# Moving the attribute multiply from GpSimd to VectorE, the scores to ScalarE and the residual to TensorE, with three buffers in the first pass

## The diff under test

In the first stage the stored rows, the keys' feature maps and the values get three buffers instead of two, and the rows are stored one turn earlier. ScalarE copies the scores out of PSUM, which VectorE did; VectorE multiplies the attributes right before it sums them, which GpSimd did. Before the experts, ScalarE multiplies the self rows by `have`, and TensorE adds these and the normalized rows in PSUM by two products with the identity; VectorE's next instruction reads them there.

```diff
+FB = 3
+PB = 3
...
-n_xT, f_s = [w(k, [128, 2, GROUP]) for k in (2, 3, 0, 1)], [w(10 + k, [R, 2, D]) for k in range(2)]
+n_xT, f_s = [w(k, [128, 2, GROUP]) for k in (2, 3, 0, 1)], [w(k, [R, 2, D]) for k in (10, 11, 14)]
...
-                if g > 3:
-                    func_out(g - 4)
+                if g > 2:
+                    func_out(g - 3)
...
-            def attr_times(c):
-
-                h = c % ATTRS
-                pool.wait_ge(s(f"third_in{h}"), 32 * (c // ATTRS + 1))
-                pool.tensor_tensor(attr_s[:, h], attr_s[:, h], awe[:, None, :].to_broadcast([R, CHUNK, ED]),
-                                   ALU.mult).then_inc(s("attr_mul"), 1)
-
-            for c in range(GROUPS):
-                attr_times(c)
...
+            def residual(g):
+                k = g % CBUF
+                freed(pe, s("c_r"), 2 * (g - 1))
+                pe.wait_ge(s(f"group_in{k}"), 32 * GIN[k] + 96 * (g // CBUF + 1))
+                to = pr_(2 + 2 * (g % 2))
+                mm(to, ident[0:R, 0:R], c_xn[k], True, False)
+                pe.wait_ge(s("c_have"), 2 * g + 2)
+                mm(to, ident[0:R, 0:R], c_self[k], False, True).then_inc(s("c_gnn"), 1)
...
             for i in range(GROUPS + 4):
+                if i < GROUPS:
+                    residual(i)
                 if 0 <= i - 2 < GROUPS:
                     norm_turn(i - 2)
...
             def func_copy(g, j):
                 act.wait_ge(s("func"), 2 * g + j + 1)
                 if j == 0:
-                    freed(act, s(f"f_out{g % 2}"), 32 * (g // 2))
-                act.activation(f_s[g % 2][:, j], bank[...][0:R, 0:D],
+                    freed(act, s(f"f_out{g % FB}"), 32 * (g // FB))
+                act.activation(f_s[g % FB][:, j], bank[...][0:R, 0:D],
                                ACT.Copy).then_inc(s("f_done"), 1)
+                act.activation(sc[:, :, 2 * g + j], bank[...][0:R, D:D + 2],
+                               ACT.Copy).then_inc(s("scored"), 1)
...
-                freed(act, s("p1_sum"), 2 * (g - 2) + j + 1)
+                freed(act, s("p1_sum"), 2 * (g - PB) + j + 1)
...
+            def have_self(g):
+                k = g % CBUF
+                act.wait_ge(s("have"), 1)
+                act.wait_ge(s(f"group_in{k}"), 32 * GIN[k] + 96 * (g // CBUF + 1))
+                for j in range(2):
+                    act.activation(c_self[k][:, j], c_self[k][:, j], ACT.Copy,
+                                   scale=have[:, 2 * g + j:2 * g + j + 1]).then_inc(s("c_have"), 1)
...
             def p1_edges(c):
+                h = c % ATTRS
+                v.wait_ge(s(f"third_in{h}"), 32 * (c // ATTRS + 1))
+                v.tensor_tensor(attr_s[:, h], attr_s[:, h], awe[:, None, :].to_broadcast([R, CHUNK, ED]),
+                                ALU.mult).then_inc(s("attr_mul"), 1)
                 v.wait_ge(s("attr_mul"), c + 1)
                 v.tensor_reduce(ew_n[:, c * CHUNK:(c + 1) * CHUNK], attr_s[:, c % ATTRS], AX.X,
                                 ALU.add).then_inc(s("attr_used"), 1)
...
-            def keep_scores(g):
-
-                for j in range(2):
-                    v.wait_ge(s("f_done"), 2 * g + j + 1)
-                    v.tensor_copy(sc[:, :, 2 * g + j], bank[...][0:R, D:D + 2]
-                                  ).then_inc(s("scored"), 1)
...
-            def residual(g):
-
-                k = g % CBUF
-                v.wait_ge(s(f"group_in{k}"), 32 * GIN[k] + 96 * (g // CBUF + 1))
-                for j in range(2):
-                    ins = v.scalar_tensor_tensor(c_self[k][:, j], c_self[k][:, j], have[:, 2 * g + j:2 * g + j + 1],
-                                                 c_xn[k][:, j], ALU.mult, ALU.add)
-                o.did(ins)
-
             def rows(g):
 
                 k = g % 2
-                o.settle()
+                v.wait_ge(s("c_gnn"), g + 1)
+                if g == 0:
+                    o.settle()
                 for j in range(2):
                     v.scalar_tensor_tensor(c_x1[k][:, j], accv[:, 2 * g + j, 0:D], rden[:, 2 * g + j:2 * g + j + 1],
-                                           c_self[g % CBUF][:, j], ALU.mult, ALU.add).then_inc(s("c_r"), 1)
+                                           pr_(2 + 2 * k)[:, j], ALU.mult, ALU.add).then_inc(s("c_r"), 1)
```

More of the change, by code:

```diff
@@ L59 @@
 XB = 4
+FB = 3
+PB = 3
+FOUT = [(GROUPS + FB - 1 - k) // FB for k in range(FB)]
 TOUT = [(GROUPS + XB - 1 - k) // XB for k in range(XB)]
@@ L186, in build @@
         p_phi = [acc[:, after_ew + (1 + k) * 2 * D:after_ew + (2 + k) * 2 * D].rearrange("p (j n) -> p j n", j=2)
-                 for k in range(2)]
+                 for k in range(PB)]
         tabs = sb("tabs", [QS, 8, CS])
@@ L218, in build @@
         bk_p, ones_p = sb("bk_p", [PART, PART + 1, D], BF16), sb("ones_p", [PART, 128], BF16)
+        p_v3 = sb("p_v3", [R, 2, 258])
         p_v = [[spare[0:R, (2 * k + j) * 258:(2 * k + j + 1) * 258].rearrange("p (c n) -> p c n", c=2) for j in range(2)]
-               for k in range(2)]
+               for k in range(2)] + [[p_v3[:, j, :].rearrange("p (c n) -> p c n", c=2) for j in range(2)]]
         l_self = sb("l_self", [R, 2, D])[:]
@@ L224, in build @@
         away, sel = w(6, [R, HS, JS * HIS], 4), w(10, [R, HS, JS * HIS], 4)
-        s1_t = w(14, [R, HIS])
+        s1_t = sb("s1_t", [R, HIS])[:]
         blocks_oh = w(14, [QS, CS, BLOCKS])
@@ L386, in func_out @@
                 sp.wait_ge(s("f_done"), 2 * g + 2)
-                load_rows(f"f_out{g % 2}", rows_of(func_rows, g), f_s[g % 2])
+                load_rows(f"f_out{g % FB}", rows_of(func_rows, g), f_s[g % FB])
             def third_in(q):
@@ L414, in _ @@
                 third_in(q)
-            for g in range(GROUPS - 4, GROUPS):
+            for g in range(GROUPS - 3, GROUPS):
                 func_out(g)
@@ L573, in _ @@
                                             s_.rearrange("(t e) -> t e", e=2 * R), at).then_inc(s("sd_in"), 16)
-            pool.wait_ge(s("w_in"), 16 * LOADS_EARLY)
-            def attr_times(c):
-                h = c % ATTRS
-                pool.wait_ge(s(f"third_in{h}"), 32 * (c // ATTRS + 1))
-                pool.tensor_tensor(attr_s[:, h], attr_s[:, h], awe[:, None, :].to_broadcast([R, CHUNK, ED]),
-                                   ALU.mult).then_inc(s("attr_mul"), 1)
-            for c in range(GROUPS):
-                attr_times(c)
             pool.wait_ge(s("a_done"), 6)
@@ L615, in _ @@
             pool.wait_ge(s("lr_used"), QS)
-            for k in range(2):
-                pool.wait_ge(s(f"f_out{k}"), 32 * ((GROUPS + 1 - k) // 2))
+            for k in range(FB):
+                pool.wait_ge(s(f"f_out{k}"), 32 * FOUT[k])
             pool.memset(ring[:, :, D:D + 1], 1.0).then_inc(s("ring_ones"), 1)
@@ L729, in kv_sum @@
                 for c in range(2):
-                    last = mm(bank[7][:, c * 129:(c + 1) * 129], p_phi[g % 2][:, j, c * 128:(c + 1) * 128],
-                              p_v[g % 2][j][:, c, :], False, False, skip_group_check=True)
+                    last = mm(bank[7][:, c * 129:(c + 1) * 129], p_phi[g % PB][:, j, c * 128:(c + 1) * 128],
+                              p_v[g % PB][j][:, c, :], False, False, skip_group_check=True)
                 last.then_inc(s("p1_sum"), 1)
@@ L741, in index_columns @@
                 last.then_inc(s("a_ps"), 1)
-            pe.wait_ge(s("v_ones"), 4)
+            pe.wait_ge(s("v_ones"), 2 * PB)
             mm(bank[7][:, 0:258], zeros[:, 0:128], zeros[:, 0:258], True, False, skip_group_check=True)
@@ L1026, in _ @@
             pe.wait_ge(s("wexp_in"), 16 * LOADS_LATE)
+            pe.wait_ge(s("c_r"), 2 * GROUPS)
             pe.wait_ge(s("c_xT"), GROUPS)
@@ L1067, in func_copy @@
                 if j == 0:
-                    freed(act, s(f"f_out{g % 2}"), 32 * (g // 2))
-                act.activation(f_s[g % 2][:, j], bank[ROTATION[SLOT["func", g, j] % len(ROTATION)]][0:R, 0:D],
+                    freed(act, s(f"f_out{g % FB}"), 32 * (g // FB))
+                act.activation(f_s[g % FB][:, j], bank[ROTATION[SLOT["func", g, j] % len(ROTATION)]][0:R, 0:D],
                                ACT.Copy).then_inc(s("f_done"), 1)
+                act.activation(sc[:, :, 2 * g + j], bank[ROTATION[SLOT["func", g, j] % len(ROTATION)]][0:R, D:D + 2],
+                               ACT.Copy).then_inc(s("scored"), 1)
             def kv_parts(g, j):
@@ L1076, in kv_parts @@
                 act.activation(p_exp[:, j], kv[:, 0:D], ACT.Exp).then_inc(s("p1_exp"), 1)
-                freed(act, s("p1_sum"), 2 * (g - 2) + j + 1)
-                act.activation(p_v[g % 2][j][:, :, 0:128], kv[:, D:2 * D].rearrange("p (c n) -> p c n", c=2),
+                freed(act, s("p1_sum"), 2 * (g - PB) + j + 1)
+                act.activation(p_v[g % PB][j][:, :, 0:128], kv[:, D:2 * D].rearrange("p (c n) -> p c n", c=2),
                                ACT.Copy).then_inc(s("p1_v"), 1)
@@ L1081, in kv_parts @@
```

(22 more changed lines are left out.)

## The computation

```python
xn = _layernorm(x, axis=-1)
x = x + gnn(xn, edge_attr_64, node_vec1, src, dst, ...) + mix(xn[None], ...)[0]
x = x + ffn(_layernorm(x, axis=-1)[None], ...)[0]

def gnn(h, w, snorm_n, edge_src, edge_dst, W_self, W_func, W_att):
    h_s = h @ W_self.T
    z = h @ W_func.T
    concat_z = jnp.concatenate([z[edge_src], z[edge_dst], w], axis=-1)
    e = leaky_relu(concat_z @ W_att.T, negative_slope=0.01)[:, 0]
    m = segment_max(e, edge_dst, num_segments=N)
    e_exp = jnp.exp(e - m[edge_dst])
    denom = segment_sum(e_exp, edge_dst, num_segments=N)
    alpha = e_exp / denom[edge_dst]
    agg = segment_sum(alpha[:, None] * z[edge_src], edge_dst, num_segments=N)
    h_new = h_s + agg
    deg = segment_sum(jnp.ones_like(e), edge_dst, num_segments=N)
    h_new = relu(jnp.where(deg[:, None] > 0, h_new, h))
    return h + h_new
```

## The kernel as it stood

| | us |
|---|---|
| time, median of 3 runs | 2531.12 (2519.26 to 2531.68) |
| profiled execution: time, span | 2527.76, 2526.0 |
| busy in the span: PE, DVE, ACT, POOL | 1893.9, 1576.0, 613.6, 1634.5 |
| first stage, 37 to 262 us, busy: PE, DVE, ACT, POOL | 179.01, 185.27, 74.67, 116.39 |
| one attribute multiply on GpSimd (L583), mean of 25 | 4.647 |
| last stage before the experts: starts of two residuals, one group apart (L1736) | 1988.15, 1993.26 |
| experts, 2106 to 2526 us, busy: PE, DVE, ACT, POOL | 368.43, 163.34, 144.68, 180.01 |

### Profiler output for the unedited kernel

How to read it: one execution, slowest core, us unless ns; L and a number is a source line. 1 busy time by engine, 2 the same in 40 slices (tenths; PEclk the granted TensorE clock), 3 DMA queues, 4 the chain that set the end, 5 groups by cost and what they waited for, 6 DMA issues and landing times.

```text
span 2526.0 us, 38681 instructions
## 1 busy us (share of the span) xinstructions
PE 1893.9 (75%) x10886; PEld 1529.8 (61%) x10886; DVE 1576.0 (62%) x3747; ACT 613.6 (24%) x2638; POOL 1634.5 (65%) x1242
## 2 busy tenths in 40 slices
PE   3888677747887788777777877777774557999992
PEld 2454466636765666556566665665653446888882
DVE  5878399977776566656666665666645873226263
ACT  1333288811111111111111111111100223433330
POOL 5554255588888878888888888888881077316064
PEclk8899855568998888988988898888986557999996
DMA  6786688734445544444554444445456455437373
GB/s 157 214 245 189 209 292 293 254 99 119 131 123 135 140 127 123 126 123 122 132 144 127 123 127 122 123 125 152 122 125 189 121 165 147 136 107 200 99 191 95
DMA packets 317204, 384.72 MB, mean 152 GB/s; under 512 B 120296, under 2 KB 270542, under 8 KB 313996
## 3 DMA queue, kind: packets, MB, share of 16 engines
q1 hardware_dynamic: 175745, 240.35, 30.8%
q0 software_dynamic: 141376, 143.43, 23.2%
HBM read 291.32 MB, written 91.11 MB: 151 GB/s over the span
## 4 chain that ended last, share of the span: by engine, by line
PE 34%; POOL 21%; issue 8%; DVE 7%; DMA 5%; ACT 1%; DVEq 1%; SPq 0%; ACTq 0%; POOLq 0%
PE bank L672 32%; POOL wexp L627 20%; DMA wexp<-func_rows,a_src 4%; PE bank L992 1%; POOL g_all L659 1%; PE bank L933 1%; DVEq L1513 1%; DVE acc L1763 1%; DVE onehot L1673 1%; DVE acc L1685 0%; DVE work L1523 0%; DVE work L1521 0%; DVE g_all L1736 0%; SPq L345 0%; DVE work L1531 0%
## 5 line engine op out<-in xcount | busy, mean ns | idle before, releaser
L627 POOL DMA_INDIRECT wexp<-func_rows,a_src x900 | 1124.9, 1250 | 273.9 <-issue 260.9
L672 PE MATMUL bank<-wexp,onehot 125*125 125x257 f32 x1800 | 543.1, 455 | 275.0 <-DMA wexp<-func_rows,a_src 174.6
L672 PEld LDWEIGHTS bank<-wexp,onehot 125*125 125x125 f32 x1800 | 391.7, 227 | 406.1 <-issue 299.2
L1685 DVE TENSOR_TENSOR acc<-bank,acc 125x257 f32 x450 | 190.8, 424 | 417.4 <-PE bank L672 388.7
L1673 DVE TENSOR_SCALAR onehot<-iota_r,a_rel,a_hi 125x125 f32<-125x125 f32 x900 | 290.8, 397 | 0.1
L659 POOL DMA_INDIRECT g_all<-y_d,work x100 | 127.1, 1271 | 219.8 <-DMA y_d<-g_all 118.6
L672 PE MATMUL bank<-g_all 128*128 128x256 f32 x1040 | 238.1, 382 | 9.0 <-DVE g_all L1905 4.6
L672 PEld LDWEIGHTS bank<-g_all 128*128 128x128 f32 x1040 | 193.8, 191 | 35.0 <-issue 7.7
L649 POOL DMA_INDIRECT sorted_d<-acc,work x100 | 122.1, 1221 | 142.9 <-DVEq L1853 109.5
L672 PE MATMUL bank<-work,w_s 128*128 128x250 f32 x800 | 188.4, 377 | 27.8 <-ACT work L1136 27.1
L672 PE MATMUL bank<-s_p,wexp 125*128 125x50 bf16 (+1 forms) x3600 | 144.3, 203 | 69.6 <-DVE wexp L1476 67.2
(11 more groups left out here) (272 smaller groups left out, 2671.1 us busy)
## 6 DMA issues: line engine op xcount, KB each, us to landing
wexp<-lr_d SPq DMA_DIRECT2D x75, 750.0 KB
wexp<-in_attr SPq DMA_DIRECT2D x25, 896.0 KB
g_all<-sorted_d SPq DMA_DIRECT2D x65, 256.0 KB
y_d<-g_all SPq DMA_DIRECT2D x65, 256.0 KB, 2.2
wexp<-func_rows,a_src POOLq DMA_INDIRECT x900, 4.0
sorted_d<-spare SPq DMA_DIRECT2D x48, 256.0 KB, 5.2
sorted_d<-spare SPq DMA_DIRECT2D x24, 384.0 KB, 4.7
work<-xn_rows SPq DMA_DIRECT2D x38, 224.0 KB
```

What stands on the lines that cost most here:

```text
L627: pool.indirect_dma_start(ring[:, 2 * z + k, 0:D], None, func_rows, bass.IndirectOffsetOnAxis(ap=a_src[:, n // CS, j:j + 1], axis=0)).then ...
L672: return pe.matmul(o, l, r, start=first, stop=last_, **kw)
L1685: v.tensor_tensor(to, bank[3 + z % 2][0:R, 0:D + 1], to, ALU.add).then_inc(s("summed"), 1)
```

## Measured

Change in run time: -2.6%.

The changed kernel takes 2461.8 us (2460.16 to 2463.27, 4 runs) against 2528.9 us, a ratio of 0.9741 with a 95% interval of 0.9713 to 0.9769: 67 us less. The forecast of 2497 us (2466 to 2526) had the direction and about half of the size.

The account below looks back on a forecast made before the run. VectorE was taken to bound the first stage while GpSimd multiplies beside it, and its residual to cost time before the experts. The terms summed to 2531 - 15 - 19 = 2497 us, between 2466 and 2526.

Parts of the forecast that it names:

- the first stage at 15 us: First stage, 37 to 262 us: VectorE needs about 7 us a group plus index work, some 210 us instead of 225.
- The scores were priced at 0.2 us of VectorE's time: First stage: the change takes 0.2 us of score copies a group from VectorE, beside the normalizations' 2.0 us under GpSimd's multiply.
- TensorE standing 5.94 us behind VectorE: First stage: while GpSimd multiplied, TensorE stood 5.94 us behind VectorE and went on at half its earlier rate.
- GpSimd's hold on VectorE: First stage: beside GpSimd's multiplies a pair of normalizations takes 8.06 us instead of 0.70; about 2.0 us a group goes away.
- Third buffers and earlier store: First stage: three buffers and the earlier store end ScalarE's waits for the stored rows; no separate size given.
- The stage before the experts: Before the experts: VectorE loses the residual, 0.87 us of a 5.1 us group, 22 us over 25 groups; counted as 19.
- The step most at risk: Before the experts: denser work brings TensorE to 2.4 GHz for most of the stage; 3.6 us a group then hides.
- The rival: Before the experts: TensorE's clock stays at 1.2 GHz, 7.2 us a group, 52 us more, 2568 us; slower given 0.10.

## Afterwards

### Why the prediction was too small

**The main cause.** The change gains 67 us, 49 of them in the first stage and 16 before the experts by the traces. The largest single part is that ScalarE copies the scores, so that TensorE no longer waits for VectorE to do it. In the kernel before, TensorE waited 34.0 us for that copy over the first stage (28 to 284 us; us in all, times, longest):

```profile
PE bank L672 <- DVE sc L1364: 34.0, 13, 11.9
```

In the changed kernel none of TensorE's waits in that stage is for the scores. With that copy alone put back on VectorE the kernel took 2494.7 us, 33 us more than changed. The multiply back on GpSimd costs 21 us, the residual back on VectorE 17 us, two buffers and the late store 7 us. These sum to 78.6, more than the whole 67, because the first stage's parts need each other: the multiply moved alone into the old kernel brought only 8 us. The scores moved alone into the old kernel were not run.

**The step that failed: the first stage at 15 us; it measured 49.** The prediction added up VectorE's own work, found it unchanged with the multiply moved over, and so left the stage near 210 us instead of 225. In the same bounds, from 37 us to the end of the last sum, it came to 184.5 us. The terms were right: the normalizations fell from 1343 to 396 ns, the multiply took 2.28 us, and VectorE was busy for 191.6 us over the stage before and for 184.2 us after. What it missed was the idle time. Before, the stage ran 256 us (28 to 284), and TensorE, busy for 206.5, stood still for 50 us of them, VectorE, busy for 191.6, for 64. After, it runs 207 us (28 to 235), with TensorE busy for 194.0 and VectorE for 184.2: 13 and 23 us are left (granted clock 0.92 before and 0.98 after). So VectorE's work did not set the stage's length before; the engines' waits for each other did.

**The scores were priced at 0.2 us of VectorE's time, and were worth 33.** The copy of 125x2 numbers was not dear, its place was: it frees a PSUM bank, into which TensorE writes its products, and on VectorE it stood behind that engine's other work in program order. The row that the prediction read as TensorE standing 5.94 us behind VectorE names the scores (`DVE sc`) as what TensorE waited for. With the scores back on VectorE, TensorE waited 3.4 us for that copy in each of the six groups (of 25) in which it also turns index columns for VectorE, and VectorE in turn 3.8 to 5.5 us for those columns: a ring, in which each of the two waits for the other in turn, of mostly 13.4 us a group against 8.9 with the copy on ScalarE. Moving the multiply to VectorE puts 2.28 us more in front of that copy, which is why the multiply alone gave so little: it was 18 us ahead of the old kernel at the first index columns and level with it at the last.

**The start of the first stage was left out.** 8 us of the 49 are won before the first sum of attributes. In the kernel before, GpSimd issued indirect loads until 37.4 us, and VectorE waited 10.72 us for GpSimd's first product:

```profile
41.96 2.29 DVE L1349 TENSOR_REDUCE acc<-wexp 125x32 f32<-125x2048 f32 x1 [10.72 <-POOL wexp L583]
```

With the multiply on VectorE the first sum starts at 33.7 us, and with the multiply alone put back on GpSimd at 42.2 us again.

**GpSimd's hold on VectorE: right in kind.** The prediction said that VectorE is held back while GpSimd multiplies. With GpSimd multiplying a scratch buffer that nobody reads, the changed kernel lost 48 us and a normalization took 1092 ns again; so the overlap costs by itself, and not only through the product. The Trainium skill, page "SBUF — State Buffer", section "Who interferes with whom", says that VectorE and GpSimd share a pair of ports, that the one which comes first has it for its whole instruction, and that a reduction does not contend. This trace agrees: a pair of normalizations of 0.70 us took 4.23 us and ended 0.47 us after GpSimd's multiply, and the reductions stayed at 2.29 us. That hold was not what the multiply's move gained in the changed kernel, though: with the multiply back on GpSimd and normalizations of 1077 ns, but VectorE spared the multiply, the stage took 186.7 us from its first sum to its last, against 185.5 us changed.

**Third buffers and earlier store: right, and small.** ScalarE's waits for stored rows fell from 79.9 to 4.0 us, and came back in full (91.4 us) with two buffers and the late store; the kernel lost 7 us by it, a loss near the noise. A long wait of an engine with time to spare says little about the end.

**The stage before the experts: right, 19 us forecast, 16 measured.** VectorE lost 0.87 us of a 5.1 us group and TensorE gained two products of 512 columns. The step most at risk was TensorE's clock, and it came as said: the granted clock went from 0.50 to 0.90 over the first 73 us of the stage, TensorE being busy for 56.7 of them. With the residual back the clock was at 0.50 again and 17 us were gone. What the clock gave and what VectorE's shorter work gave was not taken apart. The rival, a clock that stays at 1.2 GHz and a time of 2568 us, did not happen. One place of the shortfall is seen at the start: in the first groups there ScalarE's product by `have` came late, and TensorE waited 2.11 us for it in one of them.

TensorE goes on waiting for ScalarE's product in the later groups, 0.80 and 0.34 us in turn, and VectorE for the logits that TensorE makes behind it (stage before the experts after the change):

```profile
1897.41 2.01 PE L664 MATMUL bank<-g_all,ident 125*125 125x512 f32 x2 [2.11 <-ACT g_all L1185]
...
1919.90 1.12 PE L664 MATMUL bank<-work,ident 125*125 125x512 f32 x2 [0.80 <-ACT work L1185]
...
1922.67 0.17 DVE L1773 TENSOR_TENSOR work<-bank,rb_bc 125x12 f32<-125x12 f32 x1 [0.98 <-PE bank L664]
1922.76 0.73 DVE L1768 TENSOR_SCALAR acc<-work 125x256 f32<-125x256 f32 x2
...
1923.93 1.12 PE L664 MATMUL bank<-work,ident 125*125 125x512 f32 x2 [0.34 <-ACT work L1185]
...
1926.79 0.73 DVE L1768 TENSOR_SCALAR acc<-work 125x256 f32<-125x256 f32 x2
```

Two passes of 512 columns took 2.01 us early in the stage and 1.1 us later, and a group then took 1926.79 - 1922.76 = 4.0 us, those around it 4.5 and 4.0 in turn.

### What to carry to other kernels

Price an instruction that releases a buffer or a PSUM bank by what waits for the release and by what stands in front of it on its engine, not by its own length: a copy of 0.2 us was worth 33 us here. When two engines are each busy three quarters of a stage or a little more and wait for each other, look for the ring, and forecast from its sum; the idle time in it is what a change can win. A ring that closes in only some of the groups, six of 25 here, can still take back what the others win. Parts of a change that open one ring are not additive: put each back alone before saying which of them paid.

### What the runs showed of the hardware

The hold between VectorE and GpSimd goes both ways. With GpSimd multiplying a scratch buffer beside VectorE's own multiply, VectorE's multiply of 2048 elements, whose two inputs both lie in SBUF, stayed at 2.27 to 2.29 us in all 25 cases. In ten of them the two engines' multiplies overlapped; VectorE's had begun first each time, by 0.01 to 2.27 us, and GpSimd's, 4.50 us at the least, took up to 6.66 us and ended 4.37 to 4.52 us after VectorE's. In one case it began at 176.18 us, when VectorE had been in its own multiply since 174.25, and took 4.75 us. A comparison of 75x1499 elements on VectorE, which started while GpSimd was working, went from 1.71 to 4.75 us. The Trainium skill, page "GPSIMD Engine Reference", section "Elementwise — side-by-side cycle accounting", gives 4497 ns on GpSimd and 2293 ns on VectorE for an elementwise addition of 2048 float32 numbers. The traces agree for the multiply: 4.50 to 4.53 us undisturbed and 2.28 us.
